# An interaction kernel with its products spread between table lookups, and another layout of the compared ids

### What is the reference?

```python
e = jnp.stack([tbl_0[ids[:, 0]], ..., tbl_26[ids[:, 26]]], axis=1)      # (2048, 27, 128)
dot = jnp.einsum('bnd,bmd->bnm', e, e)
z = dot.reshape(2048, 27 * 27)[:, idx]                                  # the 351 pairs j > i
h = jnp.concatenate([z, dense_ctx], axis=1)
h = jnp.maximum(h @ W_top1 + b_top1, 0.0)                               # 367 x 512
h = jnp.maximum(h @ W_top2 + b_top2, 0.0)                               # 512 x 256
return h @ W_top3
```

### What was edited?

Four things are done at once. On TensorE, `look_up` can run a few of the products after each chunk; the first tile's products of a macro tile are dealt out over its lookup groups 0 and 1, the second tile's over groups 2 and 3. Groups 4 and 5 of a macro tile are looked up after its first rows are turned, not in the macro tile ahead; the last macro tile goes the same way, with its products in one piece. A group's two tables share one PSUM bank. The ring of one-hot tiles has eight places, not six. The ids that are compared lie in three runs of 172 words (86 for the one-table group) with two unused words after each. The pairs are packed by seven copies on VectorE, in another order (the rows of `w1` follow it), where there were 26.

```diff
+ID_RUNS = 3
+HOT_W = MACRO + 2
...
+def pair_blocks():
+    return [(1, 0, 8, 0, 8, 8), (1, 0, 16, 0, 8, 16), (1, 0, 24, 0, 2, 24), (3, 8, 4, 0, 4, 4), (6, 4, 2, 0, 2, 2),
+            (13, 2, 1, 0, 1, 1), (26, 1, 0, 0, 1, 1)]
...
-    OHR = 6
+    OHR = 8
...
-        id_rows = sb("id_rows", [P, NO, MACRO], i32)
-        hot = [sb(f"hot{s}", [P, 2, MACRO], f32r) for s in range(OHR)]
+        id_rows = [sb(f"id_rows{g}", [P, ID_RUNS, n * HOT_W // ID_RUNS + 2], i32) for g, (k, n) in enumerate(GROUPS)]
+        hot = [sb(f"hot{s}", [P, 2 * HOT_W], f32r) for s in range(OHR)]
...
@@ tensor
+            def look_up(m, g, t=None, quads=()):
                 k, n = GROUPS[g]
-                banks = [open_bank(("look", m, k + i)) for i in range(n)]
+                bank = open_bank(("look", m, g))
...
                     for i in range(n):
-                        seen = hot[x % OHR][0:ROWS_P, i, :]
-                        nc.tensor.matmul(banks[i][:, 0:MACRO], table_hi[k + i][0:ROWS_P, c, :], seen,
-                                         start=(c == 0), stop=False)
...
+                        seen = hot[x % OHR][0:ROWS_P, i * MACRO:(i + 1) * MACRO]
+                        half = bank[:, i * MACRO:(i + 1) * MACRO]
+                        nc.tensor.matmul(half, table_hi[k + i][0:ROWS_P, c, :], seen,
+                                         start=(c == 0 and i == 0), stop=False, skip_group_check=True)
...
                     last.then_inc(hot_used, 1)
+                    if quads and quads[c + 1] > quads[c]:
+                        products(t, quads[c], quads[c + 1])
...
+            FIRST_QUADS = (0, 0, 0, 0, 0, 4, 8, 12, 16)
+            THEN_QUADS = (16, 18, 20, 22, 24, 26, 28, 30, 32)
+
             def macro(m):
                 turn_rows(2 * m)
-                look_up(m + 1, 0)
-                products(2 * m)
+                look_up(m, 4)
+                look_up(m, 5)
+                if m > 1:
+                    layer3(m - 2)
+                if m < LAST:
+                    look_up(m + 1, 0, 2 * m, FIRST_QUADS)
                 if m > 0:
                     turn_feats(m - 1)
-                look_up(m + 1, 1)
+                if m < LAST:
+                    look_up(m + 1, 1, 2 * m, THEN_QUADS)
+                else:
+                    products(2 * m, 0, QUADS)
                 if m > 0:
                     layer1(m - 1)
-                look_up(m + 1, 2)
-                turn_rows(2 * m + 1)
+                if m < LAST:
+                    turn_rows(2 * m + 1)
                 if m > 0:
                     layer2(m - 1)
-                look_up(m + 1, 3)
-                products(2 * m + 1)
-                look_up(m + 1, 4)
-                if m > 0:
-                    layer3(m - 1)
-                look_up(m + 1, 5)
-
-            for g in range(len(GROUPS)):
+                if m < LAST:
+                    look_up(m + 1, 2, 2 * m + 1, FIRST_QUADS)
+                    look_up(m + 1, 3, 2 * m + 1, THEN_QUADS)
+
+            for g in range(4):
                 look_up(0, g)
-            for m in range(LAST):
+            for m in range(MACROS):
                 macro(m)
-            turn_rows(TILES - 2)
-            turn_feats(LAST - 1)
-            products(TILES - 2)
-            layer1(LAST - 1)
-            layer2(LAST - 1)
+            turn_rows(TILES - 1, 0, TG - 1)
             turn_tail(0)
             layer1_tail(0)
             layer3(LAST - 1)
             layer2_tail(0)
-            turn_rows(TILES - 1)
+            turn_rows(TILES - 1, TG - 1, TG)
             layer3_tail(0)
-            products(TILES - 1)
+            products(TILES - 1, 0, QUADS)
...
@@ scalar: both tables of a group in one copy for each tile; groups 4 and 5 after copy_turned(2 * m)
@@ vector
-                    nc.vector.tensor_scalar(hot[x % OHR][0:ROWS_P, 0:n, :], id_rows[0:ROWS_P, k:k + n, :],
+                    width = n * HOT_W // ID_RUNS
+                    nc.vector.tensor_scalar(hot[x % OHR][0:ROWS_P, 0:n * HOT_W].rearrange("p (a b) -> p a b", a=ID_RUNS),
+                                            id_rows[g][0:ROWS_P, :, 0:width],
                                             row_ids[CHUNKS[k]][0:ROWS_P, c:c + 1], None, ALU.is_equal
                                             ).then_inc(hot_made, 1)
...
             def macro(m):
+                make_hot(m, 4, 6)
+                make_hot(m, 5)
+                if m > 0:
+                    pack_pairs(m - 1, 0, 2)
+                if m > 1:
+                    copy_y(m - 2)
+                if m == LAST:
+                    return
                 make_hot(m + 1, 0)
-                make_hot(m + 1, 1, 0, OHR)
+                make_hot(m + 1, 1, 0, 4)
+                if m > 0:
+                    copy_feats_t(m - 1)
+                make_hot(m + 1, 1, 4)
+                make_hot(m + 1, 2, 0, 6)
                 turn_blocks(2 * m)
...
+                make_hot(m + 1, 2, 6)
+                make_hot(m + 1, 3, 0, 4)
                 if m > 0:
                     weigh_h2(m - 1)
...
+                make_hot(m + 1, 3, 4)
+                make_hot(m + 1, 4, 0, 6)
                 turn_blocks(2 * m + 1)
```

More of the change, by code:

```diff
@@ L18, in feature_order @@
     return [f for f in range(len(table_rows)) if f not in one_hot], one_hot
+def pair_blocks():
+    return [(1, 0, 8, 0, 8, 8), (1, 0, 16, 0, 8, 16), (1, 0, 24, 0, 2, 24), (3, 8, 4, 0, 4, 4), (6, 4, 2, 0, 2, 2),
+            (13, 2, 1, 0, 1, 1), (26, 1, 0, 0, 1, 1)]
 def pair_rows(order):
     rows = []
[L24 to L27, removed]
+    for count, step, r0, c0, height, width in pair_blocks():
+        for b in range(count):
+            for r in range(height):
+                for c in range(width):
+                    j, i = order[b * step + r0 + r + 1], order[b * step + c0 + c]
+                    rows.append(max(i, j) * (max(i, j) - 1) // 2 + min(i, j))
+    assert sorted(rows) == list(range(FEATURES * (FEATURES - 1) // 2))
     return rows
@@ L70, in build @@
     STAGE_USE = [STAGE[:k].count(STAGE[k]) for k in range(NO)]
-    bank_uses = [("look", 0, k) for k in range(NO)]
+    bank_uses = [("look", 0, g) for g in range(4)]
     for m in range(MACROS):
[L75 to L78, removed]
+        bank_uses += [("turn", 2 * m, g) for g in range(TG)] + [("look", m, 4), ("look", m, 5)]
+        bank_uses += [("look", m + 1, g) for g in (0, 1) if m < LAST]
+        bank_uses += [("turn", 2 * m + 1, g) for g in range(TG)]
+        bank_uses += [("look", m + 1, g) for g in (2, 3) if m < LAST]
     use_of = {u: i for i, u in enumerate(bank_uses)}
@@ L142, in build @@
         pairs_packed = sem("pairs_packed")
-        last_packed = sem("last_packed")
         dense_in = sem("dense_in")
@@ L169, in load_ids @@
                     sp.wait_ge(hot_made, (m - 1) * OPM + FIRST_STEP[g + 1])
-                sp.dma_start(id_rows[:, k:k + n, :],
-                             ids_t[m:m + 1, k:k + n, :].broadcast_to([P, n, MACRO])).then_inc(ids_in[g], 16)
+                width = n * HOT_W // ID_RUNS
+                ids = ids_t[m:m + 1, k * HOT_W:(k + n) * HOT_W].rearrange("o (a b) -> o a b", a=ID_RUNS)
+                sp.dma_start(id_rows[g][:, :, 0:width], ids.broadcast_to([P, ID_RUNS, width])).then_inc(ids_in[g], 16)
             def load_weights():
@@ L207, in _ @@
                     load_ids(m, g)
-                    if g == 1 and m >= 3:
-                        store_y(m - 3)
+                if m >= 3:
+                    store_y(m - 3)
             store_y(LAST - 2)
@@ L248, in open_bank, with turn_rows @@
                 return look[i % BANKS]
-            def turn_rows(t):
-                for g in range(TG):
+            def turn_rows(t, first=0, last=TG):
+                for g in range(first, last):
                     r = (t * TG + g) % RING
@@ L255, in turn_rows @@
                     for i in range(GROUP):
-                        last = nc.tensor.transpose(bank[:, i * P:(i + 1) * P], rows[r][:, i * DIM:(i + 1) * DIM],
+                        done = nc.tensor.transpose(bank[:, i * P:(i + 1) * P], rows[r][:, i * DIM:(i + 1) * DIM],
                                                    ident[:, :])
-                    last.then_inc(turned_rows, 1)
-            def look_up(m, g):
+                    done.then_inc(turned_rows, 1)
+            def look_up(m, g, t=None, quads=()):
                 k, n = GROUPS[g]
-                banks = [open_bank(("look", m, k + i)) for i in range(n)]
+                bank = open_bank(("look", m, g))
                 if m == 0:
@@ L268, in look_up, with products @@
                     for i in range(n):
-                        seen = hot[x % OHR][0:ROWS_P, i, :]
-                        nc.tensor.matmul(banks[i][:, 0:MACRO], table_hi[k + i][0:ROWS_P, c, :], seen,
-                                         start=(c == 0), stop=False)
-                        last = nc.tensor.matmul(banks[i][:, 0:MACRO], table_lo[k + i][0:ROWS_P, c, :], seen,
```

(119 more changed lines are left out.)

### What did one profiled run look like?

The page is one execution under the profiler, slowest core; times in us unless marked ns, Lnnn a source line. Parts: engine busy times, 40 slices in busy tenths (PEclk is TensorE's granted clock), DMA queues, the critical chain, the costliest instruction groups (busy, mean ns, idle before and its releaser), DMA issues.

```text
span 426.7 us, 14073 instructions
## 1 busy us (share of the span) xinstructions
PE 355.8 (83%) x6222; PEld 327.4 (77%) x6222; DVE 231.8 (54%) x696; ACT 141.3 (33%) x295; POOL 285.6 (67%) x264
## 2 busy tenths in 40 slices
PE   0857878787998789898998899898989799787936
PEld 0857878787997789787987789778979799776725
DVE  2968846584546553585437544586348454542120
ACT  3243615151261425151251325151342335151331
POOL 4888777787777877787777886768776775710000
PEclk9989989998999999999999999999998999899988
DMA  7999723332311521232212521243112421200000
GB/s 211 243 231 234 202 78 98 78 81 70 81 52 47 155 77 52 52 124 79 75 49 55 152 73 49 52 128 86 53 52 54 129 53 38 52 22 3 2 3 0
DMA packets 18497, 36.54 MB, mean 86 GB/s; under 512 B 5676, under 2 KB 7477, under 8 KB 18436
## 3 DMA queue, kind: packets, MB, share of 16 engines
q1 hardware_dynamic: 9844, 18.59, 16.2%
q0 software_dynamic: 8192, 16.79, 15.7%
q10 hardware_dynamic: 400, 0.26, 0.2%
HBM read 35.61 MB, written 0.01 MB: 83 GB/s over the span
## 4 chain that ended last, share of the span: by engine, by line
PE 73%; ACT 8%; issue 8%; DMA 7%; DVE 3%; SPq 1%; ACTq 0%
PE look L270 20%; PE look L272 18%; PE prod L284 12%; PE mlp L296 9%; PE mlp L302 6%; ACT emb L435 5%; DMA byj<-in_tbl 5%; PE look L256 3%; DMA emb<-in_tbl 2%; ACT emb L445 1%; PE mlp L291 1%; PE look L296 1%; DVE hot L541 1%; DVE table_lo L530 1%; DVE feats L416 1%
## 5 line engine op out<-in xcount | busy, mean ns | idle before, releaser
L234 POOL DMA_INDIRECT rows<-in_tbl,index x256 | 284.7, 1112 | 89.4 <-issue 75.6
L270 PE MATMUL look<-hot,table_hi 125*128 125x256 f32 x720 | 190.7, 302 | 30.8 <-DVE hot L541 20.4
L541 DVE TENSOR_SCALAR hot<-id_rows,row_ids 125x512 fp32r<-125x512 int32 (+1 forms) x400 | 168.9, 472 | 79.1 <-PE look L272 78.0
L272 PE MATMUL look<-hot,table_lo 125*128 125x256 f32 x720 | 183.9, 291 | 0.0
L270 PEld LDWEIGHTS look<-hot,table_hi 125*128 125x128 f32 x720 | 144.2, 200 | 36.8 <-issue 17.4
L272 PEld LDWEIGHTS look<-hot,table_lo 125*128 125x128 f32 x720 | 144.4, 201 | 1.4 <-issue 1.1
L445 ACT COPY emb<-look 128x128 f32<-128x128 f32 x176 | 50.0, 445 | 199.3 <-PE look L272 146.5
L284 PE MATMUL prod<-emb 128*26 128x26 f32 x4096 | 52.9, 193 | 31.9 <-issue 23.7
L284 PEld LDWEIGHTS prod<-emb 128*26 128x26 f32 x4096 | 44.1, 104 | 41.4 <-issue 33.2
L435 ACT COPY emb<-look 128x512 f32<-128x512 f32 x64 | 64.1, 1166 | 0.0
L563 DVE STREAM_TRANSPOSE byj<-prod 128x832 f32<-128x832 f32 x16 | 16.8, 1050 | 73.9 <-PE prod L284 73.9
(11 more groups left out here) (43 smaller groups left out, 65.8 us busy)
## 6 DMA issues: line engine op xcount, KB each, us to landing
id_rows<-in_ids_t SPq DMA_DIRECT2D x40, 256.0 KB, 3.7
rows<-in_tbl,index POOLq DMA_INDIRECT x256
emb<-in_tbl SPq DMA_DIRECT2D x8, 448.0 KB
id_rows<-in_ids_t SPq DMA_DIRECT2D x8, 128.0 KB
byj<-in_tbl SPq DMA_DIRECT2D x2, 448.0 KB
byj<-in_tbl SPq DMA_DIRECT2D x1, 560.0 KB
w_sb<-in_w SPq DMA_DIRECT2D x2, 256.0 KB
w_sb<-in_w SPq DMA_DIRECT2D x1, 512.0 KB
```

The lines of the kernel that those rows point to most:

```text
L234: nc.gpsimd.indirect_dma_start(out=rows[r][:, i * DIM:(i + 1) * DIM], out_offset=None, in_=tables[f], in_offset=bass.IndirectOffsetOnAxis( ...
L270: nc.tensor.matmul(banks[i][:, 0:MACRO], table_hi[k + i][0:ROWS_P, c, :], seen, start=(c == 0), stop=False)
L272: last = nc.tensor.matmul(banks[i][:, 0:MACRO], table_lo[k + i][0:ROWS_P, c, :], seen, start=False, stop=(c == CHUNKS[k] - 1))
L541: nc.vector.tensor_scalar(hot[x % OHR][0:ROWS_P, 0:n, :], id_rows[0:ROWS_P, k:k + n, :], row_ids[CHUNKS[k]][0:ROWS_P, c:c + 1], None, ALU. ...
```

### How fast was the old version?

| | before |
|---|---|
| time, median of 3 | 427.56 us (427.49 to 429.86) |
| the profiled execution: its time, its span | 428.51 us, 426.7 us |
| TensorE matmul busy | 355.8 us (83%) |
| TensorE weight load busy | 327.4 us (77%) |
| VectorE busy | 231.8 us (54%) |
| ScalarE busy | 141.3 us (33%) |
| GpSimd busy | 285.6 us (67%) |
| mean granted TensorE clock | 0.968 |
| chain that ended last | PE 73%, ACT 8%, issue 8%, DMA 7%, DVE 3% |

### What was predicted before the run?

TensorE was taken to set the pace mid-kernel: −3.0, −1.0 and +2.0 make −2.0 us in each of seven macro tiles, −14; start −3, end −4; 427.6 − 21 = 406.6 us. Predicted 407 us, range 397 to 420.

### Faster or slower?

Change in run time: +1.2%.

| | before | after |
|---|---|---|
| time, median of 20 | 428.37 us (423.55 to 433.16) | 431.88 us (429.49 to 437.90) |
| ratio after / before, 95% interval | | 1.0116 (1.0091 to 1.0140) |
| the profiled execution: its time, its span | 428.51 us, 426.7 us | 431.77 us, 430.0 us |
| TensorE matmul busy | 355.8 us | 387.0 us |
| VectorE busy | 231.8 us | 304.4 us |

The changed kernel is slower by 1.2%. Its page first, some of its costliest groups; a row is line, engine, operation, tiles, count, then busy us and mean ns of one, then idle us before.

A forecast was written before the change was run, and what follows sets the result against it.

The forecast's parts named there:

- I expect this wait to go in 14 of 16 tiles: −3.0 us a macro tile: TensorE, mid-kernel: products dealt out between lookups lose their "issue" wait, about 1.5 us a tile; −3.0 us a macro tile.
- The gaps look meant to take the comparison out of a fast mode that blocks GpSimd: VectorE's comparison of ids: at half the rate a 512-wide one would take 0.67 us instead of 0.41, and VectorE still fits.
- TensorE waits: I put 2.0 us a macro tile on it: TensorE waits for VectorE at lookups without products between them and behind the packing copies; 2.0 us a macro tile lost.
- −1.0 us: Mid-kernel: turned rows get other work behind them and need fewer bank reads; −1.0 us a macro tile.
- The start, −3 us: Start of the kernel: two lookup groups go behind the first transposes; −3 us.
- the end, −4 us: End: lookups and an earlier transposition fill most of the 4.3 us that products wait for ScalarE's copies; −4 us.
- The slower case: Half of the comparisons' extra 12 us a macro tile shows, switching eats the issue-wait gain: about 437 us; chance 0.06.

### Why was the prediction wrong?

Forecast were 407 us, from 397 to 420, with 0.86 on faster; measured were 431.9 us and 1.2% slower. A macro tile in the middle was to take 2.0 us less and takes 0.9 more; over seven of them that is some 20 of the 25 us missed.

**The main cause.** TensorE pays 0.33 us each time it goes from lookup matmuls to the short product matmuls and back, whether 8 or 16 products stand between, and the change has it do so 24 times a macro tile. A step of four lookups takes 0.48 us, with 8 products behind it 0.91, with 16 products 1.01. A tile's products cost 5.6 us in this way, where they took 5.0 us in one piece with all their issue waits. The direct proof: in a variant in which neither GpSimd nor the comparison was in the way (half the gathers left out, ids in two runs), the same products in eight bursts instead of twelve took 404.2 us instead of 423.6 (0.942 of the kernel before on the same chip, against 0.983), and a macro tile 44.6 us instead of 47.3; eight switches at 0.33 us are 2.6 us. On top comes the slow comparison: in that same variant, ids in three runs took 432.4 us instead of 423.6 (1.011 against 0.983). With both costs the change lands at 1.2% slower.

That doesn't make one piece the better choice in the new order. In the same variant the products in one piece took 2.5% more than in twelve bursts: the issue waits came back larger (32.6 us where the kernel before had 23.7), and the granted clock fell to 0.93. Why one piece does so much worse in the new order than in the old one was not found. Of one piece, twelve bursts and eight, eight did best in this variant; portions between eight and one were not run.

**The step that failed: "I expect this wait to go in 14 of 16 tiles: −3.0 us a macro tile".** The wait did go: the issue waits before products fell from 23.7 to 6.5 us. But the wait was counted as gain with nothing against it. Over four macro tiles products and their waits fell by 13.8 us, and the lookups around them, the same in number, took 14.6 us more. The switch was named as a way to lose and given no term in the sum. Part of its price stood in the trace of the kernel before, at the two pieces of products in each macro tile: the last lookup before one is followed after 0.21 us, the first one behind it after 0.22, where 0.12 is usual.

```profile
173.94 0.28 PE L272 MATMUL look<-hot,table_lo 125*128 125x256 f32 x1
174.15 3.29 PE L284 MATMUL prod<-emb 128*26 128x26 f32 x232
...
179.23 0.39 PE L270 MATMUL look<-hot,table_hi 125*128 125x256 f32 x1
179.45 0.28 PE L272 MATMUL look<-hot,table_lo 125*128 125x256 f32 x1
```

Two such holds a macro tile are 0.4 us; 24 at 0.19 us are 4.6.

A text of the Trainium skill has this as a rule: TensorEngine Tiling (Array Packing), Key Properties, says that changing the tiling mode drains TensorE. The products lie in column tiles of 32 and the lookups use the whole array; by that rule each burst brings two such changes. The trace agrees with such a cost, 0.33 us for the pair; the page gives no price. That it is a drain, and that the tiling is what causes it, no run shows. Part of it isn't peculiar to the column tiles. Behind the matmuls of layer 2, which use the whole array, the first lookup of the changed kernel holds the next one off for 0.30 us:

```profile
212.01 3.62 PE L326 MATMUL mlp<-h,w_sb 128*128 128x256 f32 x16
215.28 0.47 PE L290 MATMUL look<-hot,table_hi 125*128 125x256 f32 x1
215.58 0.28 PE L292 MATMUL look<-hot,table_lo 125*128 125x256 f32 x1
```

Products and layers are plain float32 and the lookups fp32r, so the change of the operands' type is a rival that nothing here sets apart from the change of the tiling. Plain steps that wait for VectorE also have holds of 0.21 and 0.22 us, as the rows below show, so an engine that runs short of work is another. VectorE itself has no part in the price: in the variants with the fast comparison a step with 8 or 16 products takes the same 0.90 and 1.01 us. The price per switch is measured, its mechanism stays open.

**"The gaps look meant to take the comparison out of a fast mode that blocks GpSimd": right in effect, but it is the number of runs that does it.** The comparison went from 0.41 to 0.67 us, exactly the estimate, the narrow one from 0.28 to 0.45 (0.41 estimated). With the ids in three runs gathers took 983 ns; with two runs, and the gaps kept, 1212 ns, with single ones at 3.8 us, and the comparison was fast again. In VectorE: DVE Perf Modes, What auto-detection actually checks, the Trainium skill says that the two-port mode asks that the outermost dimensions of the one source and of the destination in SBUF be both even or equal, and in SBUF — State Buffer, Who interferes with whom, that this mode and GpSimd lock each other out. Three runs make the source's outermost dimension odd, two make it even. The compared tile is written without gaps; three runs on both sides would be equal, so the rule fits if what is written counts as one run of 516, which no run here shows. With that the traces agree: 738 ns against 492 for the 516-wide comparison, and the gathers as above.

**"TensorE waits: I put 2.0 us a macro tile on it": right in gross, half in net.** The waits for VectorE are 5.0 / 4 = 1.25 us a macro tile, and plain steps at 0.66 instead of 0.48 us, as from the first of these rows to the last, add some 0.7.

```profile
192.40 0.39 PE L290 MATMUL look<-hot,table_hi 125*128 125x256 f32 x1
192.62 0.28 PE L292 MATMUL look<-hot,table_lo 125*128 125x256 f32 x1
...
192.85 0.28 PE L292 MATMUL look<-hot,table_lo 125*128 125x256 f32 x1
193.06 0.39 PE L290 MATMUL look<-hot,table_hi 125*128 125x256 f32 x1
```

But the new order with fast comparisons waits 1.0 us as well, so the layout itself costs 48.2 − 47.3 = 0.9 us a macro tile. The bursts seem to keep it so small: on the kernel before the layout alone costs 6.6%, 455.9 us, and the changed kernel with its products in one piece takes 453.7 us, though issue waits and the clock have a part in that.

**"−1.0 us" for ScalarE: right.** 3.7 us in four macro tiles before, none after.

**The start, −3 us, and the end, −4 us.** The start gave nothing: layer 1 of the first macro tile starts at 108.60 us where it was 108.45. With light gathers and fast comparisons it starts at 105.59 us and with light gathers and three runs at 110.35, and with all gathers and two runs at 106.44, so it is the slow comparison that ate it; a row of comparisons stands on the chain there. (Light gathers are those with half of them left out.) At the end the wait of products for ScalarE went as forecast, from 4.3 to 0.7 us, but from the last steady layer 1 to the end the changed kernel takes 80.3 us where it was 81.3. Of the missing 3 us, 1.7 are a layer 1 that takes 7.14 us instead of 5.46, in a stretch in which the granted clock was 0.79 (a mixture of 2.4 and 1.2 GHz) and not 1.00.

**The slower case.** It had the right mechanism, that switching takes back what the issue waits gave: products and their waits fell by 13.8 us over four macro tiles, and lookups rose by 14.6. It was given 0.06. Its 437 us don't follow from its own terms: 6 us of comparisons less 1 for ScalarE in seven macro tiles, less 7 at the two ends, is about 456 us.

**What wasn't asked.** The ids in three runs and the bursts look like two separate gains. They hold each other: with two runs GpSimd's gathers, 1.51 us each with their pause, allow no macro tile under 48.4 us and the kernel takes 431.3 us; with three runs VectorE needs the time that the bursts give. Taking back the three runs alone leaves the kernel at 431 us, taking back the bursts alone makes it 453.7.

### What carries over to other kernels?

Before spreading short matmuls of another tiling between long ones, price the switch: compare the starts of a step with and without them. A fixed price says fewer and larger portions; here eight bursts of 16 beat twelve of 16 and 8 by 18 to 19 us for the same work, with GpSimd out of the way. But a single piece was slower than twelve bursts, so try sizes in between. And when one engine's wait goes, look for the next pace-setter within a few per cent: TensorE stood at 47.3 us a macro tile, VectorE with TensorE at 48.2 and GpSimd at 48.4, so freeing any one of them moved the time by about 2% or less.

### What did the runs show of the hardware?

- From 8 to 16 products a burst takes only 0.10 us more, 13 ns a product; in one piece the 128 products of a tile take 5.0 us, 39 ns each. About half of that are pauses: in the piece at 174 us of the kernel before, one of 1.7 us and four of 0.2 to 0.3. No burst of 8 or 16 has such a pause; what causes them ("issue" in the profile) was not found.
- In the new order the products in one piece waited longer for "issue" than in the old one (30 to 33 us against 23.7), and with half the gathers left out the granted clock fell to 0.93 in stretches where TensorE was busy 43 of 50 us. It was 1.00 where it was busy 49 of 50, but also in stretches of the kernel before with 45 of 50, so busy time alone doesn't tell it. Why the waits grew stays open.
- Taking work off TensorE can slow the kernel: with GpSimd in the lead (ids in two runs, all gathers), eight bursts took 438.3 us and twelve 431.3, the first at a granted clock of 0.945 and the second at 0.976 in the profiled executions.
